# Router of batches 0 to 2 inside attention, and the projections of q and k in three float32r passes

**Trace summary.** How to read it: one execution, slowest core, us unless ns; L and a number is a source line. 1 busy time by engine, 2 the same in 40 slices (tenths; PEclk the granted TensorE clock), 3 DMA queues, 4 the chain that set the end, 5 groups by cost and what they waited for, 6 DMA issues and landing times. The chain is left out here.

```text
span 973.4 us, 16500 instructions
## 1 busy us (share of the span) xinstructions
PE 853.3 (88%) x5976; PEld 502.7 (52%) x5976; DVE 580.5 (60%) x850; ACT 481.4 (49%) x732; POOL 669.9 (69%) x399
## 2 busy tenths in 40 slices
PE   0689998999999989999999899999999965617996
PEld 0245554545455445555554445455645444517996
DVE  1567677666765666656657766675566304634664
ACT  1345564654645555545456555554455422505664
POOL 3638887777877958778667577776677750663675
PEclk9889999999999989999999999999999995557999
DMA  5200111000011110000000000000001005233331
GB/s 164 70 1 2 39 32 46 13 13 12 12 29 28 34 28 12 12 13 12 12 13 12 12 12 13 12 12 13 13 12 23 13 23 206 88 130 86 92 91 33
DMA packets 48634, 36.44 MB, mean 37 GB/s; under 512 B 32043, under 2 KB 39591, under 8 KB 48560
## 3 DMA queue, kind: packets, MB, share of 16 engines
q1 hardware_dynamic: 43728, 22.83, 9.1%
q0 software_dynamic: 4832, 12.63, 4.1%
HBM read 27.00 MB, written 8.10 MB: 36 GB/s over the span
## 5 line engine op out<-in xcount | busy, mean ns | idle before, releaser
L460 POOL TENSOR_TENSOR psum_keys<-psum_keys,probs 128x1024 f32<-128x1024 f32 x192 | 467.4, 2434 | 188.4 <-ACT probs L484 173.0
L544 DVE TENSOR_REDUCE mx<-max_scores 128x2 f32<-128x1024 f32 x252 | 307.7, 1221 | 220.9 <-PE max_scores L673 220.9
L484 ACT ACTIVATE probs<-scores 128x1024 f32<-128x1024 f32 x256 | 249.3, 1024 | 211.2 <-PE scores L656 211.2
L686 PE MATMUL values<-probs,v 128*64 128x512 f32 x1024 | 245.6, 601 | 0.0
L673 PE MATMUL max_scores<-k_hi,q_for_max 64*128 64x512 f32 x504 | 118.2, 461 | 30.8 <-DVE mx L544 25.3
L686 PEld LDWEIGHTS values<-probs,v 128*64 128x64 f32 x1024 | 70.9, 139 | 119.0 <-issue 108.9
L673 PEld LDWEIGHTS max_scores<-k_hi,q_for_max 64*128 64x128 f32 x504 | 49.1, 186 | 147.8 <-issue 90.8
L656 PE MATMUL scores<-max_rows,ones_rows 64*128 64x512 f32 x512 | 103.3, 394 | 0.0
L652 PE MATMUL scores<-q_lo,k_hi 64*128 64x512 f32 x512 | 102.8, 393 | 0.0
L654 PE MATMUL scores<-q_hi,k_lo 64*128 64x512 f32 x512 | 102.8, 392 | 0.0
L650 PE MATMUL scores<-q_hi,k_hi 64*128 64x512 f32 x512 | 102.7, 392 | 0.0
(11 more groups left out here) (144 smaller groups left out, 943.9 us busy)
## 6 DMA issues: line engine op xcount, KB each, us to landing
den<-den_inverse_rows SPq DMA_DIRECT2D x64, 128.0 KB, 3.0
xs<-sorted_rows SPq DMA_DIRECT2D x39, 129.0 KB, 2.1
expert_weights<-experts SPq DMA_DIRECT2D x8, 578.0 KB, 7.8
sorted_rows<-pad_row_s SPq DMA_DIRECT2D x9, 129.0 KB, 3.4
max_rows<-neg_max SPq DMA_DIRECT2D x64, 2.0 KB, 2.0
den_by_query<-den SPq DMA_DIRECT2D x64, 2.0 KB, 2.0
den_inverse_rows<-den_by_query SPq DMA_DIRECT2D x64, 2.0 KB, 1.6
out<-row_out,row_id POOLq DMA_INDIRECT x39, 2.6
```

The source lines that it names most:

```text
L460: nc.gpsimd.tensor_tensor(ps[half][:], ps[half][:], pr[:, g % RING, :], ALU.add).then_inc(key_sums, 1)
L484: nc.scalar.activation(pr[:, g % RING, :], s_ps[g % 2][:], ACT.Exp, scale=SCALE).then_inc(exp_done, 1)
L544: nc.vector.tensor_reduce(mx2[:, t, :, kt], max_tile(STEPS * u + 2 * t + kt), AX.X, ALU.max).then_inc(red_done, 1)
L686: last = nc.tensor.matmul(o_ps[r, :], vb[p][:, kt, r], pr[:, g % RING, cols(a)], start=(kt == 0), stop=(kt == TPB - 1))
```

**Timings so far.**

| | before |
|---|---|
| median of three runs | 974.15 us |
| profiled execution, its own time | 975.17 us |
| its span in the trace | 973.4 us |
| TensorE busy | 853.3 us (88%) |
| VectorE, ScalarE, GpSimd busy | 580.5, 481.4, 669.9 us |
| attention, its last TensorE work ends | at 810.5 us |
| first load of sorted rows by the experts | at 877.45 us |

**Computes.**

```python
h = _L0_tok_ref(x, conv_w)                                  # (4, 1024, 128)
h = h + _L0_attn_ref(_layernorm(h), W_qkv, W_out, b_out)
h = h + _L0_ffn_ref(_layernorm(h), Ws, bs, W1, b1, W2, b2)

# attention
q, k, v, t = split(x @ W_qkv)                               # 8 heads of 64 each
out1 = softmax(q @ k.T * 64 ** -0.5) @ v
out2 = (exp(-|i - j| / e) / row sums) @ t
attn = concat(out1, out2) @ W_out + b_out

# feed-forward
logits = xt @ Ws + bs                                       # 8 experts
routes, prob_max = argmax(logits), max(softmax(logits))
out = expert[routes](xt) * prob_max                         # gelu(xt @ w1 + b1) @ w2 + b2
```

**Patch.** The router of batches 0 to 2 is put into the timetable of attention: its statistics, transposes (`rt`), logits (`lg`), choice, ranks (`rk`) and scatters run in the batch after, and its TensorE results pass through the `misc` bank. The router phase after attention handles the last batch alone. Projections of q and k: the weights and x are each split into a high and a low float32r part, and one projection is three float32r matmuls over the full array (high by high, low by high, high by low) in place of two float32 matmuls on halves. The buffer of normalized heads, `o_heads`, is halved, so the output product (`out`) moves 8 steps earlier, and the normalization and the scans of the next batch move in the timetable. `choose`, `take_logits`, `take_ranks` and `place_rows` hold the code of the old router unchanged in its arithmetic.

```diff
-            dve.append((before + 11.3 + 16 * half, ("stats", b, half)))
-        dve.append((before + 31.3, ("var", b)))
-        act.append((before + 31.8, ("sqrt", b)))
-        dve.append((before + 39.3, ("scale", b)))
+            dve.append((before + 5.3 + 8 * half, ("stats", b, half)))
+        dve.append((before + 19.6, ("var", b)))
+        act.append((before + 19.9, ("sqrt", b)))
+        dve.append((before + 23.3, ("scale", b)))
         for t in range(TPB):
-            act.append((before + 41.45 + 2 * (t // QUAD) + 0.01 * t, ("xn", b, t)))
+            act.append((before + 25.45 + t // 2 * 2 + 0.01 * t, ("xn", b, t)))
...
         for x, half in ((45.6, 0), (46.9, 1)):
             pe.append((before + x, ("xt", b, half)))
             act.append((before + x + 0.3, ("xt", b, half)))
-        for x, kind, half in ((7.3, "fwd", 0), (13.8, "fwd", 1), (29.8, "both", 1), (43.3, "both", 0)):
+            act.append((before + x + 0.4, ("xh", b, half)))
+            dve.append((before + x + 0.5, ("xl", b, half)))
+        for x, kind, half in ((31.3, "fwd", 0), (39.3, "fwd", 1), (43.3, "both", 1), (47.3, "both", 0)):
             dve.append((here + x, (kind, b, half)))
         for x, half in ((54.9, 0), (62.9, 1)):
             pe.append((here + x, ("tp", b, half)))
             dve.append((here + x + 0.6, ("tp", b, half)))
-        late = 12 if b == BATCH - 1 else 0
-        for x, half in ((14.9, 0), (22.9, 1)):
+        late = 12 if b == LAST else 0
+        for x, half in ((6.9, 0), (14.9, 1)):
             pe.append((after + x + late, ("out", b, half)))
             dve.append((after + x + late + 0.6, ("out", b, half)))
+        if b < LAST:
+            dve.append((after + 11.3, ("rstats", b, 0)))
+            dve.append((after + 21.6, ("rstats", b, 1)))
+            dve.append((after + 27.3, ("rvar", b)))
+            act.append((after + 27.8, ("rsqrt", b)))
+            dve.append((after + 29.8, ("rscale", b)))
+            for t in range(TPB):
+                act.append((after + 33.45 + t // 2 * 2 + 0.01 * t, ("rxn", b, t)))
+            for x, half in ((38.9, 0), (41.6, 1)):
+                pe.append((after + x, ("rt", b, half)))
+                act.append((after + x + 0.3, ("rt", b, half)))
+            pe.append((after + 49.6, ("lg", b)))
+            dve.append((after + 49.9, ("lg", b)))
+            dve.append((after + 51.7, ("choose", b)))
+            act.append((after + 52.3, ("rex", b)))
+            pe.append((after + 53.6, ("rk", b)))
+            dve.append((after + 53.9, ("rk", b)))
+            dve.append((after + 59.3, ("place", b)))
+            for i in range(QUAD):
+                pool.append((after + 60.7 + 4 * i, ("scatter", b, i)))
...
+
+    one = c.ohb[b % 2]
+    last = nc.tensor.matmul(dst[r], c.up[:, r], one[:].rearrange("p a b -> p (a b)"), start=True, stop=False)
+    for d in range(1, TPB):
+        last = nc.tensor.matmul(dst[r, d * EXPERTS:], c.on[:, r], one[:, 0:TPB - d, :].rearrange("p a b -> p (a b)"),
+                                start=False, stop=(b == 0 and d == TPB - 1))
+    if b > 0:
+        for t in range(TPB):
+            last = nc.tensor.matmul(dst[r, t * EXPERTS:(t + 1) * EXPERTS], c.on[:, r], c.acc[:, b - 1, :],
+                                    start=False, stop=(t == TPB - 1))
+    return last
...
-        wqk_s = sb("w_qk", [P, 2 * PAIRS, 2 * DHEAD])
+        xh, xl = sb("x_hi", [P, SEQ], F32R), sb("x_lo", [P, SEQ], F32R)
+        wqh, wql = [sb(f"w_qk_{part}", [P, 2 * PAIRS, 2 * DHEAD], F32R) for part in ("hi", "lo")]
...
-        ov = sb("o_heads", [P, 2 * PAIRS, SEQ])
+        ov = sb("o_heads", [P, PAIRS, SEQ])
...
         xn = c.rows[:, :, 0:DIM]
...
+                    elif kind == "scatter":
+                        _, b, i = e
+                        pool.wait_ge(slot_done, b + 1)
+                        pool.wait_ge(rxn_ready, TPB * (b + 1))
+                        for t in (b * TPB + 2 * i, b * TPB + 2 * i + 1):
+                            nc.gpsimd.indirect_dma_start(xd, bass.IndirectOffsetOnAxis(c.slot[:, t:t + 1].bitcast(U32), 0),
+                                                         c.rows[:, t, :], None).then_inc(scattered, 16)
...
+                        if u >= PAIRS:
+                            pool.wait_ge(misc_full, MISC_FULL["out", u // PAIRS - 1, part])
+                        nc.gpsimd.tensor_tensor(ov[:, u % PAIRS, cols(part)], oc[part][:], dn[:], ALU.mult).then_inc(norm_done, 1)
                     else:
...
+                nc.scalar.activation(wqh[:], wqk_s, ACT.Copy).then_inc(wqh_done, 1)
...
+                    elif kind == "rsqrt":
+                        act.wait_ge(rvar_ready, u + 1)
+                        nc.scalar.activation(rs2[:, 1, :], rs2[:, 0, :], ACT.Sqrt).then_inc(rstd_ready, 1)
+                    elif kind == "rxn":
+                        tile = u * TPB + part
+                        act.wait_ge(rscale_ready, u + 1)
+                        act.wait_ge(misc_full, MISC_FULL["xt", u, 1])
+                        nc.scalar.activation(xn[:, tile, :], c.h[:, tile, :], ACT.Identity, bias=rs2[:, 7, part:part + 1],
+                                             scale=rs2[:, 6, part:part + 1]).then_inc(rxn_ready, 1)
+                    elif kind == "rt":
+                        act.wait_ge(misc_full, MISC_FULL[e])
+                        if u > 0:
+                            act.wait_ge(misc_full, MISC_FULL["lg", u - 1])
+                        nc.scalar.activation(xt2[:, cols(part)], bank[:], ACT.Copy).then_inc(copied, 1)
+                    elif kind == "rex":
+                        act.wait_ge(ex_in, u + 1)
+                        nc.scalar.activation(c.ex[p][:], c.lm[p][:], ACT.Exp).then_inc(ex_done, 1)
...
+                    elif kind == "xh":
+                        if u > 0:
+                            act.wait_ge(misc_full, MISC_FULL["q", PAIRS * u - 1, 1])
+                        nc.scalar.activation(xh[:, cols(part)], place(("xt", u, part)), ACT.Copy).then_inc(xh_done, 1)
...
+                    elif kind == "xl":
+                        if u == 0 and part == 0:
+                            dve.wait_ge(wqh_done, 1)
+                            nc.vector.tensor_tensor(wql[:], wqk_s, wqh[:].bitcast(F32), ALU.subtract).then_inc(wql_done, 1)
+                        dve.wait_ge(xf_done, 2 * u + part + 1)
+                        dve.wait_ge(xh_done, 2 * u + part + 1)
+                        nc.vector.tensor_tensor(xl[:, cols(part)], xf[:, cols(part)], xh[:, cols(part)].bitcast(F32), ALU.subtract).then_inc(xl_done, 1)
...
+                    elif kind == "rstats":
+                        dve.wait_ge(added, ADDED["out", u, part])
+                        norm_stats(nc, dve, chain, c.h[:, u * TPB:(u + 1) * TPB, :], st2, range(part * QUAD, (part + 1) * QUAD))
+                    elif kind == "rvar":
+                        if u > 0:
+                            dve.wait_ge(rxn_ready, TPB * u)
+                        norm_var(nc, dve, chain, st2, mv2, rs2, rvar_ready)
+                    elif kind == "rscale":
+                        norm_scale(nc, dve, chain, mv2, rs2, rstd_ready, u, rscale_ready)
+                    elif kind == "choose":
+                        if u == 0:
+                            dve.wait_ge(later_in, 16 * LATER)
+                            link(nc.vector.tensor_copy(c.rows[:, :, ROW_ID].bitcast(I32), ids_s[:]))
+                        choose(nc, dve, link, c, u, u, l_done, ex_in, oh_done, acc_done)
+                    elif kind == "lg":
+                        dve.wait_ge(later_in, 16 * LATER)
+                        dve.wait_ge(misc_full, MISC_FULL["lg", u])
+                        take_logits(nc, c, small_bank().rearrange("p (t e) -> p t e", e=EXPERTS), l_done)
+                    elif kind == "rk":
+                        dve.wait_ge(misc_full, MISC_FULL["rk", u])
+                        take_ranks(nc, c, small_bank().rearrange("p (t e) -> p t e", e=EXPERTS), u, ranked)
+                    elif kind == "place":
+                        dve.wait_ge(ex_done, u + 1)
+                        place_rows(nc, dve, link, c, u, u, ranked, slot_done)
...
-                        pe.wait_ge(xf_done, 2 * before[1] + before[2] + 1)
+                        pe.wait_ge(xh_done, 2 * before[1] + before[2] + 1)
                     elif before[0] in ("tp", "out"):
                         pe.wait_ge(added, ADDED[before])
+                    elif before[0] == "lg":
+                        pe.wait_ge(l_done, before[1] + 1)
+                    elif before[0] == "rk":
+                        pe.wait_ge(ranked, before[1] + 1)
                     else:
                         pe.wait_ge(copied, COPIED[before])
...
-                        pe.wait_ge(xf_done, 2 * (u // PAIRS) + part + 1)
-                        w = wqk_s[:, 2 * (u % PAIRS) + (kind == "k"), :]
-                        for a, r in enumerate(heads):
```

(134 more changed lines are left out.)

189 lines of the change are left out of this document (70 added, 119 removed).

**Effect.** The edit cost 1.7% of the run time.

The changed kernel takes 992.76 us (median of 4 runs, 991.22 to 993.08) against 974.62 us for the kernel before on the same chip: a ratio of 1.0172, with a 95% interval of 1.0156 to 1.0188. It is 18 us slower, where 33 us less was forecast.

A forecast was written before the change was run, and what follows sets the result against it. TensorE was taken to bound attention, and a serial chain ending in GpSimd's scatters the time after it. The sum was 974 - 32 - 25 + 14 + 6 + 4 = 941 us, range 931 to 953 us.

The forecast's parts named there:

- The router phase after attention: After attention: with one batch left, 8 scatters in place of 32 end near 839 us, about 32 us gained.
- the scatters on GpSimd: In attention: 24 moved scatters put 30 us on GpSimd, which has room but gets them bunched; 4 us added.
- waits on the shared bank and a longer start: Shared bank in attention, and splitting weights and x ahead of the first projection: may take 6 us more.
- The lighter projections: Projections of q and k on TensorE: each of 128 sheds about 0.2 us, 25 us gained.
- the spacing of 0.24 us: Projections on TensorE: a float32r pass follows another after 0.24 us, so three take 0.72 us at most, against 0.91.
- The forecast's own way to end slower: Attention: scatters (30 us) and router waits (20 us) come on the path, projections gain nothing: 1006 us; chance of slower 0.02.
- The router's added TensorE work: In attention: router transposes, logits and ranks take 4 to 5 us a batch at full clock, 14 us for three batches.

**Why the prediction was wrong.**

**The main cause.** The forecast was 941 us, the kernel takes 992.8. The router phase after attention did lose 33.7 us (67.0 to 33.3; 32 were forecast), but attention grew by 51.7 us, where the forecast had it all but unchanged. About half of that growth comes from VectorE standing behind GpSimd: a VectorE instruction that reads SBUF alone, with two inputs or as a tensor_scalar of eight elements a lane, gets done only when GpSimd's running instruction has ended, most often its sum of the probabilities over keys (its key sum, 2.4 us each), so 0.17 us becomes 2.40. The change puts more such instructions there (46 late ones, where it was 21). The reduction of the maxima behind them comes late, TensorE waits in order (53.6 us of idle time before the maxima where it was 30.8), and after the longer gaps it runs at 1.2 GHz for a while: eight values matmuls took 3.61 us, not 1.89. With GpSimd's key sums cut to 8 columns in both kernels, the changed one takes 932.8 us and the one before 942.1: the sign turns, and 27 of the microseconds that the change cost are gone. Attention then grows by 25.1 us, not 51.7; that other half does not hang on GpSimd's sums; what is known of it stands below, with the projections and the router. With the low part of x (x_lo, which the split projections need) computed from PSUM in place of SBUF, the subtraction takes at most 0.69 us where it took up to 2.83, and the kernel 986.2 us in place of 992.8.

The Trainium skill, "SBUF — State Buffer", section "Who interferes with whom", says that an instruction of VectorE with two SBUF inputs contends for a shared pair of ports with one of GpSimd that reads SBUF, that one in a two-port mode contends with GpSimd too, and that whichever is issued first has the pair for the whole instruction while the other is fully blocked. The traces agree: all 46 late VectorE instructions fit the end of a GpSimd instruction that had started first within 0.2 us, and the reductions of the maxima, which have one input, took 1.22 us on average in both kernels.

**Busy shares were read as room to spare.** This step failed: VectorE had 132 of 200 us busy and GpSimd 148, and so the forecast had no term for the work added to VectorE (the router's small steps, the split of x), 4 us for the scatters on GpSimd, as GpSimd had 52 us to spare, and 6 us for waits on the shared bank and a longer start. Room in an engine's busy share did not keep its small instructions from waiting for another engine's long one. The scatters, on which the forecast looked for trouble, were not it: none of the 46 late instructions ended with one. The page before had the cue: 25.3 us of TensorE's idle time was put down to the maxima, and the trace before has an eight-element tensor_scalar that takes 2.30 us until GpSimd's sum ends. Summing the trace, TensorE's idle time in attention grew by 25.1 us (44.6 to 69.7) and its time at 1.2 GHz by 18.9 us, half of which is lost against 2.4 GHz.

**The lighter projections did not exist.** The forecast had 128 projections shed 0.2 us each, 25 us. There are 64 (248 + 8 instructions, four to a projection), so the term was twice too large before anything else. And the three passes hold TensorE for 0.89 us, not 0.72: the spacing of 0.24 us was read between passes in the same array mode, while here the first pass holds it for 0.34 us and the last for 0.32. With the router moved but the projections left as they were, the kernel took 973.6 us; with the passes but x_lo of batch 0 used throughout, 980.0. So the passes cost some 6 us (a rough figure, as the intervals of the two times just meet), where 25 were to be gained, and splitting x costs 13 us more. In the forecast's sum this is the term that was furthest off: 25 us gained became 19 us lost, 44 of the 52 us between forecast and result. The forecast's own way to end slower, 1006 us, had the projections gaining nothing, but put 30 us on the scatters. The Trainium skill, "TensorEngine Tiling (Array Packing)", section "Key Properties", says that a change of tiling mode drains TensorE. The longer first and last pass would fit that, but a pass of the maxima is also followed after 0.33 us where the tiles of the array stay as they are, and no run here set the two apart; that part is open.

**What was right, and what by luck.** The router phase was right (33.7 us for 32), and the kernel with the router alone, its projections as they were, shows it undisturbed: phase 33.6 us shorter, attention 32.5 us longer, 973.6 us in all. Without the term for the projections the forecast adds up to 974 - 32 + 14 + 6 + 4 = 966 us, 8 us from that, but two of its terms were off in opposite ways. The router's added TensorE work was sized high: TensorE's time at 2.4 GHz grew by 5.4 us (706.2 to 711.6) and that at 1.2 GHz by 7.2 us, together about 9 us at 2.4 GHz, where 14 were forecast. Most of the rest of the 32.5 us is 18.1 us of idle time (44.6 to 62.7), where 10 were forecast for waits, start and scatters.

**What fell on the way.** The router's scale chain looked like a cost of its own (gaps of 3.1 us). Moved to GpSimd, its gaps went and the time did not (975.5 against 973.6 us): the scan and VectorE's next sum of probabilities then stood behind the same key sums and held TensorE up. That reads as a cost of the load of both engines on SBUF in that stretch, and not of one chain in it, though this time alone would also fit a cost of the router's TensorE work and its waits on the shared bank. How much of it an order of work made for that would win back wasn't tried. With the key sums cut, TensorE still idles for 8 us more than in the kernel before and takes some 11 us more at 2.4 GHz (7.0 + 8.8 / 2); which part of it is the router's work, the passes or the waits between them was not taken apart.

**What to carry to other kernels.**

Before moving small work to an engine with room, look in its timeline for instructions of that form that take ten times their shortest time, and at what ends with them: the price of a small VectorE instruction beside a busy GpSimd is GpSimd's running instruction, and it is paid by whatever stands behind it in order. In these traces an operand in PSUM, a reduce, a bn_stats or a reciprocal, or a GpSimd with little to do avoided it, but a stall that is only moved can come up again at the next instruction. Count instructions to a job before multiplying a saving, and read the price of a matmul at the switch to and from its neighbours, not inside a run of its own kind.

**What the runs showed of the hardware.**

- The lateness goes with where the operands lie and with what GpSimd is doing, not with the work to be done: a tensor_scalar of 128x8 took 0.17 us or 2.40 us, and a 128x512 subtraction with one operand in PSUM 0.66 to 0.69 us each time, with both in SBUF up to 2.83 us.
- It is mutual: a key sum of GpSimd that began just after a VectorE scan on SBUF (390.84 us, the scan at 390.80) took 3.43 us, against 2.34 us for the shortest. VectorE's reductions, bn_stats and reciprocals were never late in attention: the longest that began while GpSimd ran took 1.23, 0.29 and 0.21 us. A tensor_scalar is late with its one input at 128x8 (0.17 or 2.40 us), but at 128x1 took 0.14 us all four times with GpSimd running.
- A float32r pass of 512 columns on the full 128x128 array took 0.23 us from its start to the next when another such pass came after it, as long as a pair of passes on 64 rows each; three of them between matmuls on other tiles took 0.89 us, the same as two float32 matmuls side by side on column halves (0.91).
- The price of a gap in TensorE's work is not the gap alone: behind the one of 3.12 us the granted clock was 0.53, and eight values matmuls took 3.61 us in place of 1.89. It is not so behind every gap: after one of 2.62 us (at 196 us) the granted clock stayed at 1.00.
